# A decoder layer on one core: every butterfly on the vector engine, and a new order of the work

### What is the reference?

```python
q, k, v = x @ Wq.T + bq, x @ Wk.T + bk, x @ Wv.T + bv
phi_q, phi_k = elu(q) + 1, elu(k) + 1
lin = (phi_q * cumsum(phi_k * v, axis=1)) * 32 ** -0.5      # over the 256 rows of a batch
x = layernorm(x + lin @ Wo.T + bo)
# 32 query heads of 16 columns, 8 key heads; keys and values are the context itself
x = layernorm(x + softmax(qh @ ch.T / 4) @ ch)
# h_bitlinear(a, w): a Hadamard transform (fwht) of a's rows, 8-bit rounding by the row's
# largest value, and a matmul with a ternary w
gate, up = h_bitlinear(x, w_gate), h_bitlinear(x, w_up)     # 512 -> 2048
x = layernorm(x + h_bitlinear(silu(gate) * up, w_down))     # 2048 -> 512
```

### What does the change do?

Five things are done at once.

1. All butterflies are DVE's (`c_fly` for both halves), and so are the four additions of the 512-column transform (a new step `d_had` on DVE in place of POOL's `d_hT`).
2. The output bias no longer goes through POOL. It is a fourth set of rows in `brow` and `bsel`, and `x_o` on PE begins each half with one bf16 matmul that adds it, as the other three biases are added already. DVE's `x_o` then adds `x_in` itself. `x_fetch` waits for that addition.
3. `y1` has two buffers, chosen by the batch's parity, and `s_out` reads the residual from `y1`. POOL's copy into `r2` is gone.
4. `x_q`, `x_v` and `c_up.0` get the waits that they need when they come ahead of `x_k` and `c_gate`.
5. The strings of `orders` and their PSUM slots are new for all engines.

```diff
         orders = {
-            "sp": """t_load.1-2 s_mT.1-2 t_load.2-2 t_load.0-1 x_split-1 x_stack.0-1 x_fetch x_stack.1-1 s_mT.0-1 c_store.0-3
+            "sp": """t_load.2-3 t_load.0-2 x_fetch-1 x_split-2 x_stack.0-2 t_load.1-2 x_stack.1-2 s_mT.0-2 s_mT.1-2 c_store.0-3
                 c_store.1-3""",
...
-            "pool": """t_lower.2.0-3 t_lower.2.2-3 d_hT-3 s_copy-2 t_lower.0.0-2 t_lower.0.2-2 x_prep-1 c_fly.1.0-3 c_fly.1.1-3
-                c_fly.1.2-3 c_fly.1.3-3 x_o.1-1 t_lower.1.0-2 t_lower.1.2-2 c_dn.0-3 d_ln-2 c_dn.1-3""",
+            "pool": """x_o.1-2 x_prep-2 t_lower.1.0-3 t_lower.1.2-3 t_lower.2.0-3 s_copy-2 t_lower.2.2-3 d_ln-3 c_dn.0-3 t_lower.0.0-2
+                c_dn.1-3 t_lower.0.2-2""",
...
                 def x_fetch(self, n):
                     after(sp, xT_made, n - 1)
-                    after(sp, xbo_made, n - 1)
+                    after(sp, ln1, n - 1, 1)
                     load_x(n)
...
                 def x_o(self, n, t):
...
+                    o = region("O")[:, t * D:(t + 1) * D]
+                    mm(o, bsel[:, 3, 0:P], brow[:, :], start=True, stop=False)
                     for c in range(DC):
-                        last = mm(region("O")[:, t * D:(t + 1) * D], phiq[:, c, t * P:(t + 1) * P], wT["o"][:, c, :],
-                                  start=c == 0, stop=c == DC - 1)
+                        last = mm(o, phiq[:, c, t * P:(t + 1) * P], wT["o"][:, c, :], start=False, stop=c == DC - 1)
...
                 def x_o(self, n, t):
                     unit_filled(dve, "O", n)
-                    after(dve, xbo_made, n)
-                    yf = y1[:, :, :].rearrange("p l d -> p (l d)")
-                    nc.vector.tensor_tensor(yf, region("O"), yf, ALU.add).then_inc(ln1.sem, 1)
+                    after(dve, q0_made, n - 2)
+                    nc.vector.tensor_tensor(y1[:, n % 2].rearrange("p l d -> p (l d)"), region("O"),
+                                            x_in[:, :, :].rearrange("p l d -> p (l d)"), ALU.add).then_inc(ln1.sem, 1)
...
-                    after(dve, res_made, n)
-                    r = r2[:, :, 256 * h:256 * h + 256]
-                    nc.vector.tensor_tensor(r, att[:, :, :], r, ALU.add).then_inc(r2_made.sem, 1)
+                    nc.vector.tensor_tensor(r2[:, :, 256 * h:256 * h + 256], att[:, :, :],
+                                            y1[:, n % 2, :, 256 * h:256 * h + 256], ALU.add).then_inc(r2_made.sem, 1)
...
+                def d_had(self, n):
+
+                    dve.wait_ge(weights_made.sem, 12)
+                    after(dve, qd_made, n - 1)
+                    after(dve, y2_made, n)
+                    y = y2[:, :, :].rearrange("p l (c t) -> p l c t", c=DC)
+                    for j, op in enumerate((ALU.add, ALU.subtract)):
+                        nc.vector.tensor_tensor(hb1[:, :, 2 * j:2 * j + 2, :], y[:, :, 0:2, :], y[:, :, 2:4, :], op)\
+                            .then_inc(had4.sem, 1)
...
                 def c_fly(self, n, t, s):
-                    if t == 0:
-                        butterfly(dve, nc.vector, n, t, s)
+
+                    if s == 0:
+                        after(dve, d_made, n, 2 * t + 2)
+                    else:
+                        after(dve, fly[t], n, 2 * s)
...
                 def s_copy(self, n):
-
-                    after(pool, y2_made, n - 1)
-                    after(pool, ln1, n)
-                    copy(r2[:, :, :], y1[:, :, :]).then_inc(res_made.sem, 1)
+                    after(pool, c_loaded, n)
                     after(pool, OT_made, n - 1)
```

More of the change, by code:

```diff
@@ L53, in decoder_layer @@
     LEAD = 4
-    BIASES = 6
-    NB = 3
+    BIASES = 7
+    NB = 4
     assert (L, T, D, F, DK) == (256, 256, 512, 2048, 128)
@@ new lines, in decoder_layer @@
+            "dve": """t_quarter.1.0-3 t_lower.1.1-3 t_quarter.1.1-3 t_lower.1.3-3 s_pv.3-3 t_quarter.1.2-3 t_quarter.1.3-3 x_norm-2
+                s_pv.4-3 s_pv.5-3 s_out.0-3 s_pv.6-3 s_pv.7-3 x_split-2 t_abs.2-3 t_sum.2-3 s_out.1-3 t_lower.2.1-3
+                t_quarter.2.0-3 d_ln-3 t_quarter.2.1-3 t_lower.2.3-3 t_quarter.2.2-3 t_quarter.2.3-3 x_q2-2 d_norm-3 t_abs.0-2
+                d_had-3 x_k.1-1 t_sum.0-2 t_lower.0.1-2 d_hx-3 s_max.0-2 d_qx-3 s_max.1-2 s_max.2-2 s_max.3-2 t_quarter.0.0-2
+                s_max.4-2 x_q.3-1 t_quarter.0.1-2 c_up.0-3 c_up.1-3 c_fly.0.0-3 s_max.5-2 t_lower.0.3-2 c_fly.0.1-3 x_v.1-1
+                t_quarter.0.2-2 c_fly.0.2-3 t_quarter.0.3-2 c_fly.0.3-3 x_ctx-1 s_max.6-2 c_up.2-3 c_up.3-3 c_fly.1.0-3
+                c_fly.1.1-3 s_max.7-2 c_fly.1.2-3 c_fly.1.3-3 c_H.0.1-3 s_mT.0-2 x_o.1-1 c_qd.0-3 s_max.8-2 s_max.9-2 s_max.10-2
+                s_max.11-2 c_H.1.1-3 s_pv.0-2 s_max.12-2 s_max.13-2 t_abs.1-2 c_qd.1-3 c_dn.0-3 s_pv.1-2 t_sum.1-2 s_max.14-2
+                s_max.15-2 s_pv.2-2 c_norm.0-3 s_mT.1-2 c_dn.1-3 c_norm.1-3""",
@@ L523, in x_v @@
                 def x_v(self, n, t):
+                    if t == 0:
+                        after(pe, xT_made, n)
+                        pe.wait_ge(bias_set, BIASES)
                     self.key_or_value(n, "V", "v", 1, t)
@@ L666, in c_up @@
                 def c_up(self, n, j):
+                    if j == 0:
+                        after(pe, qxT_made, n)
                     self.gate_or_up(n, f"up{j}", upT, j)
@@ L767, in x_k @@
                     after(act, q_out[1], n - 1)
+                    after(act, q2_made, n - 1)
                     unit_filled(act, "K", n)
@@ L849, in _ @@
             all_batches("act", Scalar())
-        def butterfly(eng, ops, n, t, s):
-            if s == 0:
-                after(eng, d_made, n, 2 * t + 2)
-            else:
-                after(eng, fly[t], n, 2 * s)
-            other = (act_e, act_f[:, :, :])[t]
-            src, dst = (act_d[:, t, :, :], other) if s % 2 == 0 else (other, act_d[:, t, :, :])
-            src, dst = (v.rearrange("p (a two b) t -> p a two (b t)", a=2 ** s, two=2) for v in (src, dst))
-            for j, op in enumerate((ALU.add, ALU.subtract)):
-                ops.tensor_tensor(dst[:, :, j, :], src[:, :, 0, :], src[:, :, 1, :], op).then_inc(fly[t].sem, 1)
         @block.vector
@@ L1075, in scales @@
                             .then_inc(sig.sem, 1)
+                def d_had(self, n):
[6 more added lines that the diff above has]
+                            .then_inc(had4.sem, 1)
+                    after(dve, had4, n, 2)
+                    a, b = (v.rearrange("p l (a two) t -> p (l a) two t", two=2) for v in (hb1, hb2))
+                    for j, op in enumerate((ALU.add, ALU.subtract)):
+                        nc.vector.tensor_tensor(b[:, :, j, :], a[:, :, 0, :], a[:, :, 1, :], op).then_inc(had4.sem, 1)
                 def d_hx(self, n):
@@ L1141, in steps @@
                     return {"t_lower": self.t_lower, "x_prep": self.x_prep, "s_copy": self.s_copy, "x_o": self.x_o,
-                            "d_ln": self.d_ln, "d_hT": self.d_hT, "c_fly": self.c_fly, "c_dn": self.c_dn}
+                            "d_ln": self.d_ln, "c_dn": self.c_dn}
                 def t_lower(self, n, m, k):
```

108 lines of the change are left out of this document (40 added, 68 removed).

### What does the profiler show before the change?

One profiled execution on the slowest core, in us unless ns is written; L12 is line 12 of the kernel. 1 busy time (PEld: TensorE's weight loads), 2 busy tenths in 40 slices (PEclk: granted clock), 3 DMA queues, 4 the chain that ended last, 5 costly groups with the idle time before them and its releaser, 6 DMA issues.

```text
span 1968.6 us, 25333 instructions
## 1 busy us (share of the span) xinstructions
PE 1648.7 (84%) x10406; PEld 1032.4 (52%) x10438; DVE 1379.7 (70%) x1566; ACT 830.6 (42%) x784; POOL 736.5 (37%) x394
## 2 busy tenths in 40 slices
PE   7585498989898998989898989979898989987845
PEld 5342355656464555656564646556564645554523
DVE  3476677686868677686877786776877686777644
ACT  1134236353453536363543536362534536363523
POOL 1322253353526242443535252433535262433333
PEclk9796698989898999989898999989898989987877
DMA  5423112103040212122030402121030402130000
GB/s 192 62 87 113 16 20 44 30 23 41 12 62 12 44 30 44 30 35 29 17 56 12 63 12 44 30 44 31 13 51 12 62 11 44 30 49 12 7 6 11
DMA packets 100260, 75.98 MB, mean 39 GB/s; under 512 B 6057, under 2 KB 85161, under 8 KB 99634
## 3 DMA queue, kind: packets, MB, share of 16 engines
q1 hardware_dynamic: 100146, 74.36, 20.3%
HBM read 52.84 MB, written 20.97 MB: 37 GB/s over the span
## 4 chain that ended last, share of the span: by engine, by line
PE 62%; DVE 20%; DMA 8%; issue 5%; SPq 3%; ACT 2%; POOL 1%; POOLq 0%; DVEq 0%; ACTq 0%
DVE ffn_mem L861 12%; PE psum L657 11%; PE psum L513 11%; PE psum L682 6%; DMA x_in<-in_x 6%; PE psum L574 6%; PE psum L532 6%; PE psum L699 3%; PE psum L595 3%; PE psum L674 2%; PE psum L608 2%; SPq L406 2%; PE psum L637 2%; PE psum L542 1%; DVE ds L1066 1%
## 5 line engine op out<-in xcount | busy, mean ns | idle before, releaser
L1025 DVE TENSOR_REDUCE mneg<-psum 128x4 f32<-128x1024 f32 x256 | 304.9, 1218 | 48.8 <-PE psum L574 47.4
L861 POOL TENSOR_TENSOR act_f<-ffn_mem 128x1024 f32<-128x1024 f32 x64 | 208.7, 3279 | 314.3 <-DVE ffn_mem L1085 313.0
L730 ACT ACTIVATE ffn_mem<-psum 128x1024 f32<-128x1024 f32 x160 | 161.8, 1023 | 382.5 <-PE psum L674 207.3
L733 ACT ACTIVATE attn_mem<-psum 128x1024 f32<-128x1024 f32 x256 | 253.9, 1026 | 163.4 <-PE psum L608 163.4
L861 DVE TENSOR_TENSOR ffn_mem<-ffn_mem 128x1024 f32<-128x1024 f32 x128 | 318.8, 2531 | 1.1
L1134 POOL TENSOR_TENSOR grstd<-gvare,neg_half 128x1 f32<-128x1 f32 x32 | 22.4, 699 | 477.2 <-DVE gvare L924 477.2
L674 PE MATMUL psum<-ident,ffn_mem 128*128 128x128 f32 x512 | 79.5, 313 | 143.7 <-DVE ffn_mem L861 143.7
L861 POOL TENSOR_TENSOR ffn_mem<-act_f 128x1024 f32<-128x1024 f32 x64 | 178.6, 2812 | 2.5
L574 PE MATMUL psum<-kst,attn_mem 96*128 96x256 bf16 x1024 | 158.1, 288 | 7.5 <-DVE mneg L1025 4.9
L608 PE MATMUL psum<-attn_mem,kst 98*128 98x512 bf16 x512 | 156.1, 403 | 9.2 <-DMA attn_mem<-mp 4.2
L595 PE MATMUL psum<-attn_mem,vpad 128*32 128x256 f32 x2048 | 141.0, 394 | 13.7 <-ACT attn_mem L733 10.8
(11 more groups left out here) (152 smaller groups left out, 2757.8 us busy)
## 6 DMA issues: line engine op xcount, KB each, us to landing
attn_mem<-q_dram SPq DMA_DIRECT2D x192, 128.0 KB, 5.2
q_dram<-work SPq DMA_DIRECT2D x48, 256.0 KB, 2.4
x_in<-in_x SPq DMA_DIRECT2D x16, 512.0 KB, 7.6
out<-r SPq DMA_DIRECT2D x32, 256.0 KB, 2.3
ffn_mem<-in_L_ffn_w_gate SPq DMA_DIRECT2D x1, 4096.0 KB, 20.2
ffn_mem<-in_L_ffn_w_up SPq DMA_DIRECT2D x1, 4096.0 KB, 13.9
ffn_mem<-in_L_ffn_w_down SPq DMA_DIRECT2D x1, 4096.0 KB, 13.0
c_in<-in_ctx SPq DMA_DIRECT2D x16, 128.0 KB, 2.6
```

Source lines behind the costliest of these rows:

```text
L733: return nc.scalar.activation(dst, src, ACT.Exp, **kw)
L861: ops.tensor_tensor(dst[:, :, j, :], src[:, :, 0, :], src[:, :, 1, :], op).then_inc(fly[t].sem, 1)
L1025: nc.vector.tensor_reduce(mneg[:, h, t, GQ * g:GQ * (g + 1)], region(f"max{u}").rearrange("p (h t) -> p h t", h=GQ), AX_X, ALU.max, negate ...
```

### What were the times without the change?

| | us |
|---|---|
| median of 3 runs | 1961.67 |
| lowest and highest | 1960.02, 1965.5 |
| the profiled execution, its own time | 1970.46 |
| its span, from the first to the last instruction | 1968.6 |
| busy in the span: PE | 1648.7 (84%) |
| DVE | 1379.7 (70%) |
| ACT | 830.6 (42%) |
| POOL | 736.5 (37%) |

### Faster or slower?

The kernel now needs 7.7% less time.

The changed kernel takes **1811.98 us** (median of 4 runs, 1808.85 to 1813.1). The kernel before took 1962.19 beside it (4 runs). The ratio is 0.9231, with a 95% interval of 0.9213 to 0.9248. The profiled execution took 1813.1 us, with a span of 1811.3.

The account below looks back on a forecast made before the run. PE was taken as the bound, standing still 10.1 us of each 108.3 us period, mostly for butterflies. 301 + 13 x 103.5 + 88 + 86.5 + 3 = 1824 us span; + 1.9 - 8.8 gave 1817, range 1755 to 1895.

Parts of the forecast that it names:

- DVE's load: DVE's busy time per steady period, with all butterflies and the transform's four additions: from 80.4 to 82.1 us.
- PE's load: PE's floor per period without its stops and slow clock, with 0.4 us for two bias matmuls: 97.1 us.
- The butterflies' wait: PE's stop for DVE's butterflies of half 0: the 8.8 us go, with 1.5 us of slow clock.
- The input's load: PE's wait at a period's start for x, fetched behind the leaving batch's store: 1.8 us, ACT's xT copy showing by 0.5.
- The other waits: PE's remaining waits per period: second transforms 1.2 us, third scores 0.9, `s_scores.12` 0.6, four or five further ones 1.9.
- The further ones: Four or five further PE waits per period for DVE's maxima and ACT's copies, 0.3 to 0.6 each: 1.9 us.
- The start: Making the feed-forward weights ternary, up to batch 0's end: 301 us in place of 349.55, 48 us less.
- The end: The last two batches' periods: 88 us for the last but one (99.9 before), 86.5 for the last (92.5 before).
- Strided steps are not slow: Rival: DVE's butterfly steps 2 to 4 stay at 2.94 us because of their operand pattern; 2009 us, chance 0.05.
- DVE does not set the pace of the whole period: Rival: DVE's longer line keeps its 27.9 us idle and sets a period of 110.0; 1908 us, chance 0.10.
- The start did not keep its time: Rival: the weights' chain of DVE, POOL, PE and loads at the start gets no shorter; 1865 us, chance 0.08.
- The profile to be expected: Signs of being right: periods of 102 to 105 us, PE's longest regular wait for `x_in`, 1 to 3 us.

Follow-up runs that it names:

- run 3: The changed kernel without the two bf16 matmuls that add the output bias, the bias being left out of the computation: 1805.97 us.
- Run 1: The changed kernel with its new order, but the butterflies of half 1 given back to POOL: 1947.33 us.
- run 5: The changed kernel with 16 additions of 128x512 that nobody waits for put on POOL beside DVE's butterflies: 1942.13 us.
- run 4: The kernel before, in its old order, with the load of x asked for ahead of six reads of the first half of the queries: 1953.69 us.
- runs 8 and 13: 8: changed kernel with ACT's exponential table loaded early, 1808.37 us. 13: the same plus PSUM slot exchanges for rounded rows, second Hadamard pair and `s_max.7`, 1798.77 us.

### Why was the prediction right?

The forecast was 1817 us and the result is 1811.98. The mechanism is the one forecast, but two terms of the span were off and in part made up for each other, and a third error lay in the step from the span to the time.

*DVE's load.* 82.1 us were expected and 81.00 measured. The butterflies take 16 x 1.22, 0.6 us more than priced, and the additions 4 x 0.69, as priced. What made up for it was not in the sum: the last normalisation of a batch's second half took 1.65 us in the earlier trace rows and takes 0.55 now, and the rest is in small instructions. What I called at most 2 us of POOL's pieces in DVE's way is seen and small: two normalisations of x take 1.36.

*PE's load.* 97.1 expected, 97.38 measured, with the clock at 1.00. The bias matmuls cost the 0.4 that was taken (run 3).

*The butterflies' wait.* It is gone, and with it the slow clock. Run 1 shows that this needs the move, run 5 that work with two operands on POOL, put beside DVE's butterflies, brings most of the time back by interference alone.

*The input's load, 1.8 us with the 0.5 for ACT's copy in it: the step that failed in the period.* PE does not wait for x at all, and 0.24 us for ACT's copy of xT. SP's load of x and PE's transposes of it, in the period shown above:

```profile
1014.59 0.39 SPq L370 DMA_DIRECT2D x_in<-in_x  x1
```
```profile
1021.32 1.09 PE L498 MATMUL psum<-ident,x_in 128*128 128x128 f32 x8
```

I had used the landing of 7.6 us from the earlier trace rows, where x is asked for behind six reads of the queries, though I had myself said that the new order asks for it earlier. By it x would be there at 1022.2, 0.9 us behind PE. It lands in 3.8, so at 1018.4, and run 4 shows the cause. I had also read "31.2 us in 15 periods, 2.1 each" as a steady cost. Two of these waits, from PE's timeline at the start of the kernel before, are most of it:

```profile
81.53 1.94 PE L503 MATMUL psum<-ident,x_in 128*128 128x128 f32 x8 [15.15 <-DMA x_in<-in_x]
...
202.08 1.94 PE L503 MATMUL psum<-ident,x_in 128*128 128x128 f32 x8 [5.66 <-DMA x_in<-in_x]
```

The other 13 share 10.4 us, 0.8 each.

*The other waits.* The second transforms: 1.2 expected, 1.22 measured. The third scores: 0.9 and 0.71. `s_scores.12` waits for nothing (0.6 expected). The further ones: 1.9 and 1.53. With the load's terms the waits sum to 3.7 in place of 6.4, and the period to 101.1 in place of 103.5. In 13 periods that is 31 us less than forecast.

*The start.* The sums of the third weight come at 185.8 us (180 expected), the transform of batch 0 at 220.9 (215), the end of batch 0 at 305.6 (301):

```profile
185.80 8.68 DVE L927 TENSOR_REDUCE absum<-ffn_mem 128x16 f32<-128x8192 f32 x1
...
220.86 1.29 DVE L1071 TENSOR_TENSOR ffn_mem<-y 128x512 f32<-128x512 f32 x2 [1.91 <-ACT downT L754]
```

Of the 44 us by which batch 0 ends earlier, run 4, which does no more than ask for x earlier, has 8.5 in its profile (341.1 us), and run 1 has 38. Which part of the order brings the others no run shows.

*The end: the other step that failed.* I wrote: "In the period without a new batch DVE's dense order sets the pace; I walk 88." It took 99.5, as before. DVE is busy for 73.33 us of it. The window of that period and PE's two longest waits there:

```profile
1620.80:1720.30 99.50, 73.36 (x532) 45.75 (x528) 73.33 (x98) 47.05 (x46) 8.80 (x9) 0.88 0.22 30
```
```profile
1639.09 1.94 PE L630 MATMUL psum<-ident,ffn_mem 128*128 128x128 f32 x8 [9.23 <-DVE ffn_mem L1076]
...
1677.43 1.87 PE L677 MATMUL psum<-ident,ffn_mem 128*128 128x128 f32 x8 [4.79 <-DVE ffn_mem L1086]
```

The chain from the softmax output over the layer norm to the transform is covered in a steady period by the new batch's projections. Without a new batch PE stands for it, 9.23 us, and the clock falls to 0.88. I had not looked at what the new batch's work covers. No run tried this apart; it is read from the trace. It cost 11.5 us against the forecast, the start 4.6 and the last batch 1.9. With the 31 us of the periods that makes the span 12.7 us shorter than the forecast 1824. The median lies only 1.1 us below the profiled execution where I had set 8.8, so the forecast itself was 5 us off. That it came so close is in part luck: 31 us too much in the periods, and 18 and 7.7 too little in the other terms, nearly cancel.

*The rivals.* Strided steps are not slow: 1.22 us in all four. DVE does not set the pace of the whole period, though it holds part of one stage (runs 8 and 13). The start did not keep its time: it gave 44 us of the 48 forecast. The profile to be expected also named periods of 102 to 105 us, and the load of x as PE's longest regular wait; the period is 101.1, and the wait is the one for ACT's copy, 1.22 us.
